# Routing logits from rounded high and low halves, block by block; up weights loaded without a ring

## What was changed

- The logits are formed from rounded halves on both sides: VectorE splits the gate weights into gate_h and gate_l, and TensorE adds three products per half of the width (XTH by gate_h, XTH by gate_l, XTL by gate_h), declared float32r instead of float32: six products per tile instead of four.
- The turns go block by block with both halves of the width together, and the logits of a block are issued after the turns of the next block.
- VectorE begins its maxima when the scores of the first eight tiles are there.
- w_up has no ring: a quarter of it (32 experts, one half of the width) is loaded during the cross attention, together with the gate and shared weights; the other three quarters in six transfers at the start of the routing block, into buffers of their own. Each transfer takes the gate or the value columns alone, so a contiguous row of it is 32 numbers, where it was 64.
- ScalarE rounds the first four pieces before the turned blocks and the other twelve after the scores, in runs of 512 contiguous columns.
- The matrix of ones is that of the layer; the buffers SG and HT of the expert block lie in the early up weights.

```diff
+    sb = lambda n, s: ctx.enter_context(nc.sbuf_tensor(n, s, F32))
+    return {"down": sb("down", [P, NC, DM]), "up": sb("up_early", [P, 2, EARLY_UP * HE]),
+            "gate": sb("gate", [P, KD, NE]), "sh_up": sb("sh_up", [P, KD, 2 * HSH]), "sh_dn": sb("sh_dn", [HSH, DM]),
             "in": ctx.enter_context(nc.semaphore("expert_weights_in"))}
 
 
+EXPERT_LOADS = 6
+
+
+def load_up(sp, to, dram, k, v, lo, hi):
+    return sp.dma_start(to.rearrange("p (e h) -> p e h", h=HE),
+                        dram["w_up"][lo:hi, k * P:(k + 1) * P, v * HE:(v + 1) * HE].rearrange("e p h -> p e h"))
+
+
 def load_expert_weights(sp, ew, dram):
+    sp.dma_start(ew["gate"][:, :, :], dram["w_gate"].rearrange("(k p) e -> p k e", p=P)).then_inc(ew["in"], 16)
+    sp.dma_start(ew["sh_up"][:, :, :], dram["w_shared_up"].rearrange("(k p) e -> p k e", p=P)).then_inc(ew["in"], 16)
+    sp.dma_start(ew["sh_dn"][:, :], dram["w_shared_down"]).then_inc(ew["in"], 16)
     sp.dma_start(ew["down"][:, :, :], dram["w_down"].rearrange("e h c -> (e h) c").rearrange("(n p) c -> p n c", p=P))\
       .then_inc(ew["in"], 16)
-
-
-def experts(nc, ctx, x2, ew, dram, ident):
+    for v in range(2):
+        load_up(sp, ew["up"][:, v, :], dram, 0, v, 0, EARLY_UP).then_inc(ew["in"], 16)
...
-    RAW, PIECES = 4, 4 * KD
...
+    halves = [(0, 0), (0, 1), (1, 0), (1, 1)]
+    pieces = [(k, v, 2 * h + q) for k, h in halves for q in range(2) for v in range(2)]
+    at_piece = lambda x, k, v, q: x[:, k, v, q * BW:(q + 1) * BW]
...
+    late = sbs("up_late", [P, 3, 2, EARLY_UP * HE])
+    late_in = [sem(f"up_late_in{i}") for i in range(3)]
+
+    def raw_piece(x):
+
+        k, v, q = pieces[x]
+        from_ = early if x < 4 else late[:, x // 4 - 1, :, :]
+        return from_[:, v, q % 2 * BW:(q % 2 + 1) * BW]
+
+    gate_h = sbs("gate_h", [P, KD, NE])
+    gate_l = sbs("gate_l", [P, KD, NE])
...
+            for i, (k, h) in enumerate(halves[1:]):
+                for v in range(2):
+                    load_up(sp, late[:, i, v, :], dram, k, v, h * EARLY_UP, (h + 1) * EARLY_UP).then_inc(late_in[i], 16)
...
-            for x in range(PIECES):
-                for v in range(2):
-                    src, part = raw_part(x, v)
-                    pool.wait_ge(up_hi, 2 * x + v + 1)
-                    pool.tensor_tensor(part(UL), src, part(UH).bitcast(F32), ALU.subtract).then_inc(up_lo, 1)
-            pool.wait_ge(up_lo, 2 * PIECES)
+            for x, piece in enumerate(pieces):
+                pool.wait_ge(up_hi, x + 1)
+                pool.tensor_tensor(r(at_piece(UL, *piece)), raw_piece(x), at_piece(UH, *piece), ALU.subtract).then_inc(up_lo, 1)
+            pool.wait_ge(up_lo, len(pieces))
...
-            pe.wait_ge(consts, 5)
-            for j in range(NT8):
-                k, n = divmod(j, NBK)
+            pe.wait_ge(consts, 4)
+
+            def logits(n):
+
+                pe.wait_ge(xt_lo, KD * (n + 1))
+                for i in range(4 * n, 4 * n + 4):
+                    terms = [(x, g, k) for k in range(KD) for x, g in ((XH, gate_h), (XH, gate_l), (XL, gate_h))]
+                    for y, (x, g, k) in enumerate(terms):
+                        mm = pe.matmul(bk[4 + i // 8][:, i % 8 * NE:(i % 8 + 1) * NE], r(x[:, k, i * P:(i + 1) * P]),
+                                       r(g[:, k, :]), start=y == 0, stop=y == len(terms) - 1)
+                mm.then_inc(logit, 1)
+
+            for j, (n, k) in enumerate(blocks_of):
                 if j >= 4:
                     pe.wait_ge(xt_lo, j - 3)
                 for i in range(4):
                     mm = pe.transpose(bk[j % 4][:, i * P:(i + 1) * P], x2[:, 4 * n + i, k * P:(k + 1) * P], ident[:, :])
                 mm.then_inc(xt_ps, 1)
-            pe.wait_ge(xt_lo, NT8)
-            pe.wait_ge(loaded, 48)
-            for i in range(TT):
-                for n, (k, x) in enumerate([(k, x) for k in range(KD) for x in (XH, XL)]):
-                    mm = pe.matmul(bk[4 + i // 8][:, i % 8 * NE:(i % 8 + 1) * NE], x[:, k, i * P:(i + 1) * P],
-                                   gate[:, k, :], start=n == 0, stop=n == 2 * KD - 1)
-            mm.then_inc(logit, 1)
+                if j == 3:
+                    pe.wait_ge(gate_ok, 2)
+                if k == KD - 1 and n:
+                    logits(n - 1)
+            logits(NBK - 1)
...
-            for j in range(NT8):
-                k, n = divmod(j, NBK)
+            def high(x):
+
+                if x >= 4 and x % 4 == 0:
+                    act.wait_ge(late_in[x // 4 - 1], 32)
+                act.activation(r(at_piece(UH, *pieces[x])), raw_piece(x), ACT.Copy).then_inc(up_hi, 1)
+
+            def scores(n):
+
+                act.wait_ge(logit, 2 * n + 2)
+                act.activation(sc[:, 8 * n:8 * n + 8, :].rearrange("p i e -> p (i e)"), bk[4 + n][:, :],
+                               ACT.Sigmoid).then_inc(score, 1)
+
+            act.wait_ge(ew["in"], 16 * EXPERT_LOADS)
+            for x in range(4):
+                high(x)
...
+            scores(0)
+            scores(1)
+            for x in range(4, len(pieces)):
+                high(x)
...
+            dve.wait_ge(ew["in"], 16 * EXPERT_LOADS)
+            dve.tensor_copy(r(gate_h[:, :, :]), gate[:, :, :]).then_inc(gate_ok, 1)
+            dve.wait_ge(gate_ok, 1)
+            dve.tensor_tensor(r(gate_l[:, :, :]), gate[:, :, :], gate_h[:, :, :], ALU.subtract).then_inc(gate_ok, 1)
+            for j, (n, k) in enumerate(blocks_of):
...
-            dve.wait_ge(score, 2)
             for i in range(TT):
+                if i % 8 == 0:
+                    dve.wait_ge(score, i // 8 + 1)
                 mx = dve.max(top[:, i, :], sc[:, i, :])
...
-    SG = sb("SG", [P, 2, TB])
-    HT = sb("HT", [P, 2, TB])
+    SG, HT = (early[:, i, :].rearrange("p (a t) -> p a t", a=2) for i in range(2))
```

More of the change, by code:

```diff
@@ L1497 @@
 NE, TOPK, CAP, HE, HSH = 64, 6, 128, 32, 64
+EARLY_UP = 32
 EC = P // HE
@@ L1504, in expert_weights, with experts @@
 def expert_weights(nc, ctx):
-    return {"down": ctx.enter_context(nc.sbuf_tensor("down", [P, NC, DM], F32)),
+    sb = lambda n, s: ctx.enter_context(nc.sbuf_tensor(n, s, F32))
+    return {"down": sb("down", [P, NC, DM]), "up": sb("up_early", [P, 2, EARLY_UP * HE]),
+            "gate": sb("gate", [P, KD, NE]), "sh_up": sb("sh_up", [P, KD, 2 * HSH]), "sh_dn": sb("sh_dn", [HSH, DM]),
             "in": ctx.enter_context(nc.semaphore("expert_weights_in"))}
+EXPERT_LOADS = 6
+def load_up(sp, to, dram, k, v, lo, hi):
+    return sp.dma_start(to.rearrange("p (e h) -> p e h", h=HE),
+                        dram["w_up"][lo:hi, k * P:(k + 1) * P, v * HE:(v + 1) * HE].rearrange("e p h -> p e h"))
 def load_expert_weights(sp, ew, dram):
+    sp.dma_start(ew["gate"][:, :, :], dram["w_gate"].rearrange("(k p) e -> p k e", p=P)).then_inc(ew["in"], 16)
+    sp.dma_start(ew["sh_up"][:, :, :], dram["w_shared_up"].rearrange("(k p) e -> p k e", p=P)).then_inc(ew["in"], 16)
+    sp.dma_start(ew["sh_dn"][:, :], dram["w_shared_down"]).then_inc(ew["in"], 16)
     sp.dma_start(ew["down"][:, :, :], dram["w_down"].rearrange("e h c -> (e h) c").rearrange("(n p) c -> p n c", p=P))\
       .then_inc(ew["in"], 16)
-def experts(nc, ctx, x2, ew, dram, ident):
+    for v in range(2):
+        load_up(sp, ew["up"][:, v, :], dram, 0, v, 0, EARLY_UP).then_inc(ew["in"], 16)
+def experts(nc, ctx, x2, ew, dram, ident, ones):
     sb = lambda n, s: ctx.enter_context(nc.sbuf_tensor(n, s, F32))
@@ L1519, in experts @@
     r = lambda ap: ap.bitcast(F32R)
-    RAW, PIECES = 4, 4 * KD
     UH = sb("UH", [P, KD, 2, NE * HE])
     UL = sb("UL", [P, KD, 2, NE * HE])
+    early, gate, sh_up, sh_dn = (ew[n] for n in ("up", "gate", "sh_up", "sh_dn"))
+    halves = [(0, 0), (0, 1), (1, 0), (1, 1)]
+    pieces = [(k, v, 2 * h + q) for k, h in halves for q in range(2) for v in range(2)]
+    at_piece = lambda x, k, v, q: x[:, k, v, q * BW:(q + 1) * BW]
     XH = sb("XTH", [P, KD, NT])
@@ L1525, in experts @@
     WT = sb("WTT", [P, NT])
-    sh_up = sb("sh_up", [P, KD, 2 * HSH])
     sh_h = sb("sh_h", [P, KD, 2 * HSH])
     sh_l = sb("sh_l", [P, KD, 2 * HSH])
-    sh_dn = sb("sh_dn", [HSH, DM])
-    gate = sb("gate", [P, KD, NE])
     SP_ = sb("spread", [P, NC, P])
@@ L1545, in experts @@
     tri = sbs("tri", [P, P])
-    raw = sbs("up_raw", [P, RAW, NE // 4, 2 * HE])
-    on1 = sbs("on1", [P, P])
     n3 = lambda n: ctx.enter_context(nc.psum_tensor(n, [P, BW], F32))
     bk = [n3(f"e{i}") for i in range(8)]
-    loaded = sem("gate_in")
+    gate_ok = sem("gate_halves_ready")
     consts = sem("route_consts")
@@ L1570, in experts @@
     NT8 = KD * NBK
[L1571 to L1578, removed]
+    blocks_of = [(n, k) for n in range(NBK) for k in range(KD)]
     with nc.Block() as block:
@@ L1582, in _ @@
         def _(sp):
-            sp.dma_start(gate[:, :, :], dram["w_gate"].rearrange("(k p) e -> p k e", p=P)).then_inc(loaded, 16)
```

(27 more changed lines are left out.)

## The computation

```python
su = x_flat @ w_shared_up
y_s, g_s = jnp.split(su, 2, axis=-1)
shared = jax.nn.silu(g_s) * y_s @ w_shared_down
scores = jax.nn.sigmoid(x_flat @ w_gate)            # 2048 x 256 @ 256 x 64
_, topk_idx = jax.lax.top_k(scores, TOPK)           # 6 of 64 experts
w = jnp.take_along_axis(scores, topk_idx, axis=-1)
w = w / w.sum(-1, keepdims=True) * ROUTE_SCALE
...
pos = jnp.take_along_axis(jnp.cumsum(oh, axis=0), flat_e[:, None], axis=1)[:, 0] - 1
valid = pos < CAP                                   # 128 tokens per expert
...
up = jnp.einsum('ecd,edh->ech', x_disp, w_up)       # w_up: 64 x 256 x 64
g_r, v_r = jnp.split(up, 2, axis=-1)
h_r = jax.nn.silu(g_r) * v_r
out_r = jnp.einsum('ech,ehd->ecd', h_r, w_down)
...
return (shared + routed).reshape(B, T, C)
```

## Where the time went without the edit

| What | before |
|---|---|
| median of 3 runs | 1335.85 us |
| the profiled execution | 1338.96 us |
| its span | 1337.2 us |
| TensorE busy in the span | 1114.1 us (83%) |
| VectorE, ScalarE, GpSimd busy | 794.0, 573.5, 620.3 us |
| first instruction of the routing block | 948.32 us into the span |
| first product of the expert block | 1019.61 us into the span |
| granted TensorE clock, 960 to 1020 us | 0.50 |

### Its profile

How to read it: one execution, slowest core, us unless ns; L and a number is a source line. 1 busy time by engine, 2 the same in 40 slices (tenths; PEclk the granted TensorE clock), 3 DMA queues, 4 the chain that set the end, 5 groups by cost and what they waited for, 6 DMA issues and landing times. The chain is left out here.

```text
span 1337.2 us, 30726 instructions
## 1 busy us (share of the span) xinstructions
PE 1114.1 (83%) x11184; PEld 838.1 (63%) x11184; DVE 794.0 (59%) x1778; ACT 573.5 (43%) x1695; POOL 620.3 (46%) x820
## 2 busy tenths in 40 slices
PE   5993778888885649999999999998546999999994
PEld 3451556666662436666666666665545888888883
DVE  1377564445537557777777778777445444444445
ACT  1540111111100138888888888887411222222222
POOL 2133865656306227877778777876545100000000
PEclk8986575757655759999999999999557999999997
DMA  3000000000002030000000000000600000000001
GB/s 94 0 0 1 1 2 2 3 2 2 2 1 67 1 102 26 16 24 16 20 20 16 24 16 24 16 16 2 125 9 0 1 1 1 1 0 0 1 1 63
DMA packets 41678, 24.04 MB, mean 18 GB/s; under 512 B 22784, under 2 KB 41536, under 8 KB 41600
## 3 DMA queue, kind: packets, MB, share of 16 engines
q1 hardware_dynamic: 41600, 22.96, 6.5%
HBM read 16.66 MB, written 2.10 MB: 14 GB/s over the span
## 5 line engine op out<-in xcount | busy, mean ns | idle before, releaser
L1375 POOL TENSOR_TENSOR E<-E,RI 128x512 f32<-128x512 f32 x256 | 263.6, 1040 | 99.6 <-DVE RI L1431 99.2
L1294 PE MATMUL psU<-AT,Z 128*64 128x256 f32 x1024 | 138.7, 391 | 9.1 <-DVE x L1427 8.9
L1868 DVE TENSOR_TENSOR HT<-SG,e 128x512 f32<-128x512 f32 (+1 forms) x68 | 46.7, 687 | 157.3 <-PE e L1782 149.2
L1835 ACT ACTIVATE SG<-e 128x512 f32<-128x512 f32 (+1 forms) x68 | 40.7, 598 | 216.2 <-PE e L1782 216.2
L1457 POOL MEMSET ln3eps<- 128x1 f32 x1 | 0.1, 98 | 278.9 <-POOLq L1757 278.9
L1305 DVE COPY AT<-psA 128x512 f32<-128x512 f32 x128 | 88.5, 692 | 61.3 <-PE psA L1281 60.4
L1798 PE MATMUL e<-down_parts,HH 128*128 128x256 f32 (+1 forms) x544 | 108.9, 283 | 0.7 <-DVE HL L1847 0.7
L1782 PE MATMUL e<-XTH,UH 128*128 128x512 f32 (+1 forms) x256 | 102.0, 399 | 1.7 <-PEq L1580 1.6
L1782 PE MATMUL e<-XTH,UL 128*128 128x512 f32 (+1 forms) x256 | 101.0, 395 | 0.0
L1782 PE MATMUL e<-XTL,UH 128*128 128x512 f32 (+1 forms) x256 | 100.3, 392 | 0.0
L1281 PEld LDWEIGHTS psA<-ident,E 64*128 64x128 f32 x2048 | 73.6, 139 | 33.0 <-issue 23.1
(11 more groups left out here) (330 smaller groups left out, 3400.9 us busy)
## 6 DMA issues: line engine op xcount, KB each, us to landing
x_tok<-in_x_dram SPq DMA_DIRECT2D x2, 2048.0 KB, 8.2
XX<-x SPq DMA_DIRECT2D x64, 64.0 KB, 2.0
CC<-in_ctx_dram SPq DMA_DIRECT2D x64, 64.0 KB, 2.1
up_raw<-in_L_ffn_w_up_dram SPq DMA_DIRECT2D x8, 512.0 KB, 4.7
down<-in_L_ffn_w_down_dram SPq DMA_DIRECT2D x1, 2048.0 KB, 8.7
out_dram<-x SPq DMA_DIRECT2D x4, 512.0 KB, 4.2
nm_w<-in_L_attn_nm_w_dram SPq DMA_DIRECT2D x2, 128.0 KB, 5.0
WKV<-in_L_xattn_Wkv_dram SPq DMA_DIRECT2D x1, 256.0 KB, 3.2
```

The lines of the kernel that those rows point to most:

```text
L1294: mm = pe.matmul(rows(psU, d)[:, :], Z[:, qa % 2, jb, h * HD:(h + 1) * HD], AT[:, (a + d) % RA, jb, :], start=ha == 0 and jb == 0, stop=ha ...
L1375: pool.tensor_tensor(E[:, k % RE, :, :], E[:, k % RE, :, :], RI[:, k % RE, :].unsqueeze(2).broadcast_to((P, 2, NKEY)), ALU.mult).then_inc( ...
L1835: act.activation(SG[0:rows(c), c % 2, :], bk[2 * (c % 2)][P - rows(c):P, :], ACT.Silu).then_inc(sg_ok, 1)
L1868: dve.tensor_tensor(h, SG[0:rows(c), c % 2, :], bk[2 * (c % 2) + (c < NC)][0:rows(c), :], ALU.mult)\
```

## Forecast, written ahead of the run

The prediction took the routing block as one serial chain with the logits as its longest link. A gain of about 16 us minus 3 to 4 for UL and the cross attention gave 1323 us, range 1315 to 1330.

## Timing with the edit

Run time stayed within half a per cent, down by 0.49%.

The changed kernel takes 1331.89 us (median of 12 runs, 1322.43 to 1332.97), the kernel before 1336.12 us in the same comparison (12 runs, 1333.0 to 1340.91): a ratio of 0.9951, 95% interval 0.993 to 0.9973. It is faster, by about a third of the forecast 13 us. The median hides two groups: three of the twelve runs took 1322.4 to 1324.8 us, nine took 1330.8 to 1333.0 us, and nothing lies between. The profiled execution is one of the short ones (1324.77 us).

The account below looks back on a forecast made before the run.

Parts of the forecast that it names:

- the forecast 13 us: Whole kernel: the predicted gain, summed as about 16 us minus 3 to 4, giving 1323 us.
- That step: Routing block's logits: 96 single-pass products at 107 to 160 ns each, 10 to 15 us instead of 27.3.
- The likeliest case of the forecast: Whole kernel: 1323 us, range 1315 to 1330; faster by over 0.5% was given 0.85.
- The longest link: Logits in the routing block's serial chain, 957.78 to 985.10 us: to end at about 967 to 972, 13 to 18 earlier.
- about 1 us more: Routing block: the maxima of the first half start earlier too, adding about 1 us of gain.
- GpSimd's subtractions for UL: Routing block, before scaling the scores: twelve late pieces take 20 to 23 us, ending 1 to 3 us past the slack.
- Rows of w_up half as long: Block's start: 3 MB in 15 to 30 us, in time; if far slower, about 1343 us (slower: 0.04).
- Loading the first quarter of w_up: Before the routing block: the early megabyte may hold up the cross attention by 0 to 2 us.

## Review

### Why the prediction was right in its direction and wrong in its size

The main cause of the small gain: the new products are no cheaper than the old ones. The prediction took 107 to 160 ns for a 64-column product with TensorE's clock at its lower level, instead of the 213 ns of a float32 product, because one pass over 64 columns is short. That step failed. Measured at the lower level is 213 ns for the new form too, and 111 ns at the higher. A variant that multiplied XTH by both halves of the gate weights at once, 128 columns in one product (the columns of the second half then being left out of the scores), had the same 213 ns per product and took 6.8 us less for 32 products fewer. So a product with its own 128 columns of weights has a floor here, and neither 64 nor 128 columns in the new form, nor 64 in float32, cost more than it. What sets the floor is not shown, as every product in these kernels loads its own weights. The Trainium skill (TensorE: Matmul & The Clock Gate, LDWEIGHTS) gives columns / 1.2 ns for loading weights, an estimated 107 ns for 128 columns; the 111 ns at the higher clock are near it, the 213 ns at the lower are twice it, and there the measurement decides. So the 128 old products took 27.3 us, and the 96 new ones take 20.5 us at the lower clock: 6.8 us gained, where 12 to 17 were counted on.

The trace of the kernel before already held a sign of this floor. Its expert block has products of the same form with 256 columns, and at the higher clock (1.00 from 1030 to 1040 us) they start 0.11 to 0.12 us apart, hardly more than the 111 ns of 64 columns:

```profile
1034.52 0.28 PE L1798 MATMUL e<-down_parts,HH 128*128 128x256 f32 x1
1034.63 0.28 PE L1798 MATMUL e<-down_parts,HL 128*128 128x256 f32 x1
1034.75 0.40 PE L1798 MATMUL e<-down_parts,HH 128*128 128x256 f32 x2
```

What the prediction did not ask is whether the clock stays at that level. Three of the first twelve runs took 1322.4 to 1324.8 us, and in the one of them that was profiled it did not: a stretch of about 10 us at the higher clock lets the logits end 9.3 us earlier after the block's start. With it that execution took 1324.77 us; one of the longer executions, profiled later, stayed at 0.50 through the logits and took 1331.86 us. The mean granted clock, recorded for each run, fits this for the others: it is 0.847 or 0.848 in the three short ones and 0.840 to 0.843 in the nine long ones, and clock times span is nearly the same in both groups (on average 1119.7 and 1119.3 us of full speed, single runs 1117 to 1121). It should be so if the same TensorE work only ran at another clock; 9 us of waiting at the lower clock would have added 4.5. The likeliest case of the forecast, 1323 us, is what the short group takes, but by luck: a higher clock in part of the logits made most of the gain, not cheaper products, and the median is that of the long group.

The rest, from the block's first instruction to the experts' first product, in the profiled executions:

| us | before | changed, long | changed, short |
|---|---|---|---|
| first instruction to the selection's first comparison | 40.06 | 30.86 | 21.54 |
| from there to the capacity step | 22.67 | 25.64 | 25.62 |
| from there to the experts | 8.56 | 8.86 | 8.86 |
| the block | 71.29 | 65.36 | 56.02 |
| experts and last layer norm | 317.59 | 317.50 | 317.72 |

- The longest link was expected to bring about 16 us, with VectorE's maxima of the first eight tiles starting before the last scores and so giving "about 1 us more" of it. The maxima came so; the rest of the link did not. In a long execution the first row gains 9.2 us, of which the last scores bring about 8.2.
- GpSimd's subtractions for UL were expected to become the new limit, by 1 to 3 us (1 to 4 by the forecast's own figures: an end at 991 to 994 us, against 987 us and about 3 us of slack). This was right. The twelve behind the logits took 21.6 us beside VectorE (20 to 23 were given), and VectorE waits 3.1 us for the scaled scores. With four more pieces rounded ahead of the scores this wait was gone and the block 3.11 us shorter.
- Rows of w_up half as long were expected to need 15 to 30 us, and, if slower still, to make the kernel slower than before: the 3 MB came in about 18 us (176 and 165 GB/s over 948 to 966 us in the two profiled executions), and nothing waited for them.
- Loading the first quarter of w_up (1 MB) during the cross attention was expected to hold that up by 0 to 2 us: from its first load to the layer norm it was 458.7 us before and 458.9 us after, although the cross attention's own next loads were issued at 496.85 instead of 486.06 us.

The block thus gives 5.9 us in a long execution and 15.3 us in a short one. The run times give less against the mean of before (1336.5 us): 4.4 us for the nine long and 12.9 us for the three short ones. The execution profiled before took 1338.96 us, 2.4 us over that mean; which stage makes up this difference is not known, as only one execution of it was profiled. Stages that the change does not touch move too: the routing block began at 945.2 to 948.1 us in four profiled executions whose programs are alike up to there.

Left open is what decides whether TensorE is granted the higher clock, and how long. The kernel before had it too, for about 4 us in its turns (0.67 on average from 950 to 960 us), and was back at 0.50 within half a microsecond of its first product, which followed 1.8 us without work. With turns added ahead of the block the clock was up at its start (1323.1 to 1329.5 us in six runs), and still it fell to 0.50 within 4 us of the first logits and stayed there to their end. The Trainium skill (TensorE: Matmul & The Clock Gate, Part 1) says that the engine is throttled by default and that activity releases it; the same instructions were released in one execution here and not in another, so this alone does not tell the two apart.

### What to carry to other kernels

Before counting on cheaper passes, look at how far apart the starts of the products are, and at what clock: where a narrow product already takes as long as one with twice its columns, only fewer products help, so put the column blocks side by side (what adding the blocks up afterwards would cost was not measured here). A chain of many narrow products can, as here, run at either level of TensorE's clock from one execution to the next; give both times, and profile one execution of each group before explaining the median. When a long link of a serial block shrinks, look at which other engine's work was hidden behind it, here GpSimd's subtractions, and feed it earlier.

### What was not expected of the hardware

In one execution TensorE stayed at 0.50 of its clock for 27 us with work in every window (17.09 us busy of the 18 from 948 us, all 10 from 966 to 976 us, granted clock 0.50), while in the experts' products of 256 and 512 columns the mean granted clock was 0.99. The same program was granted the higher clock for about 10 us of the same stretch in another execution, and the two spans differ by 8.3 us (1330.1 against 1321.8 us). And 128-byte rows, half as long as before, came at 176 GB/s (948 to 966 us of the same long execution), where 256-byte rows had come at 210 GB/s (950 to 960 us of the kernel before), a ratio of 0.84; half the rate had been feared. The Trainium skill (DMA: Bandwidth & Descriptors, Why small descriptors are slow) counts three cycles on top of each packet's 32-byte beats; by that the ratio would be an estimated (128/7)/(256/11) = 0.79, and the measured 0.84 is near it.
